# Weight quantisation by sign and magnitude masks on VectorE alone, one sum earlier, weight transposes three units earlier

## The diff under test

The thresholds at plus and minus become one cut on the magnitude. Bit masks on the 16-bit words of the bf16 weights part magnitude and sign; the magnitude is compared with the cut, multiplied by the scale, and the sign is put back with an OR. VectorE does all steps for all three tiles; GpSimd's share and the second cut go. Tile 0's sum of magnitudes is taken in two halves inside the prologue's last block, and its scales ahead of turn 0. The units that hold each step move, as do the transposes (unit 22 to 19) and the two steps after them. `quantised_last` and `ternary_made` are dropped. The cut diff:

```diff
-        w_cut = sb("w_cut", [P, 3, 2, 32])
+        w_cut = sb("w_cut", [P, 3, 32])
...
@@ -363,10 +363,11 @@
 
         AT_ATTN3, AT_WO, AT_LN2, AT_H2 = 1, (2, 3), 6, (7, 8)
         AT_ATTN = (9, 17, 25)
-        AT_TOP, AT_BOUNDS = 28, 30
-
-        AT_TERNARY = ((0, 1, 2, 3, 4), (5, 9, 10, 11, 12), (13, 14, 17, 18, 19))
-        AT_W = 22
+        AT_TOP, AT_BOUNDS = 26, 28
+
+        AT_QUANTISE = ((0, 1, 2, 3, 4), (6, 7, 8, 9, 10), (13, 14, 15, 16, 18))
+        AT_SCALES = (None, 5, 12)
+        AT_W = 19
         AT_FFN = (10, 11, 12, 13, 14, 15, 16, 18, 19, 21, 22, 23, 24, 26, 27, 28)
         AT_LEAVE = 21
         AT_RMS = (22, 30)
@@ -594,13 +595,6 @@
             for r in range(2):
                 weights_to_bf16(r)
 
-
-            for r in range(2):
-                pool.wait_ge(ternary_made, r + 1)
-                w, ternary, change = by_group(w_bf[:, r, :]), by_group(w_pos[:, r, :]), by_group(w_neg[:, r, :])
-                steps.then(nc.gpsimd.tensor_tensor(change, ternary, w, ALU.subtract))
-                nc.gpsimd.tensor_tensor(w, w, change, ALU.add).then_inc(quantised, 1)
-            pool.wait_ge(quantised, 2)
 
             def squares_step(i, s):
 
@@ -1002,7 +996,7 @@
                             ins = turn_in(dst[:, (4 * c + t) * P:(4 * c + t + 1) * P],
                                           src[:, 4 * (n % 2) + t, c * P:(c + 1) * P], ident_bf[:])
                 else:
-                    pe.wait_ge(quantised_last, 1)
+                    pe.wait_ge(quantised, 3)
                     src = w_bf[:, 2, :].rearrange("p (t h) -> p t h", h=H)
                     for hc in range(4):
                         for t in range(KC):
@@ -1291,9 +1285,17 @@
                 steps.then(v.tensor_reduce(flag_f[:], qn_ps[0:1, 0:HEADS], AX.X, ALU.min))
                 v.tensor_scalar(flag[:], flag_f[:], -1.0, 1.0, ALU.mult, ALU.add).then_inc(flag_made, 1)
 
+            def sum_magnitudes(r, groups):
+
+                w = w_bf[:, r, :].rearrange("p (g n) -> p g n", n=GROUP)
+                steps.done(v.tensor_reduce(w_sum[:, r, groups], w[:, groups, :], AX.X, ALU.add, apply_absolute_value=True))
+
             for i in range(BLOCKS):
                 if i:
                     largest_norms(i - 1)
+                if i == BLOCKS - 1:
+                    dve.wait_ge(stage_free, 1)
+                    sum_magnitudes(0, slice(0, 1024 // GROUP))
                 for grp in range(3):
                     if i == 0 and grp == 2:
                         ln_scale(tiles_of(2, BLOCKS - 2))
@@ -1308,6 +1310,7 @@
                         ins.then_inc(gates_made, 1)
                     split_low(i, grp)
                     if i == BLOCKS - 1 and grp == 1:
+                        sum_magnitudes(0, slice(1024 // GROUP, 2048 // GROUP))
                         make_flag()
             dve.wait_ge(split_made, 3 * BLOCKS)
             dve.wait_ge(normed_made, BLOCKS)
@@ -1362,40 +1365,36 @@
 
                 if r == 2:
                     dve.wait_ge(ffn_w_in[r], 16)
-                    v.tensor_copy(w_bf[:, r, :], w_stage[:, r % 2, :]).then_inc(stage_free, 1)
-                dve.wait_ge(stage_free, r + 1)
-                steps.then(v.tensor_reduce(w_sum[:, r, :], w_bf[:, r, :].rearrange("p (g n) -> p g n", n=GROUP), AX.X,
-                                           ALU.add, apply_absolute_value=True))
+                    steps.then(v.tensor_copy(w_bf[:, r, :], w_stage[:, r % 2, :]))
+                if r:
+                    dve.wait_ge(stage_free, 2)
+                    sum_magnitudes(r, slice(0, 2048 // GROUP))
+                steps.wait()
                 steps.then(v.tensor_scalar(w_scale[:, r, :], w_sum[:, r, :], 1.0 / GROUP, None, ALU.mult))
                 steps.then(v.tensor_scalar(w_scale[:, r, :], w_scale[:, r, :], 1e-8, None, ALU.max))
-
-                steps.done(v.tensor_scalar(w_cut[:, r, 0, :], w_scale[:, r, :], 0.5 + 2.0 ** -9, None, ALU.mult))
-                steps.wait()
-                v.tensor_scalar(w_cut[:, r, 1, :], w_scale[:, r, :], -(0.5 + 2.0 ** -9), None,
-                                ALU.mult).then_inc(scales_made, 1)
+                v.tensor_scalar(w_cut[:, r, :], w_scale[:, r, :], 0.5 + 2.0 ** -9, None, ALU.mult).then_inc(scales_made, 1)
 
             def quantise(r, op):
 
 
-                w, pos, neg = by_group(w_bf[:, r, :]), by_group(w_pos[:, r % 2, :]), by_group(w_neg[:, r % 2, :])
+                w, size, hat = w_bf[:, r, :], w_pos[:, r % 2, :], w_neg[:, r % 2, :]
 
                 def over_group(t):
                     return t.unsqueeze(2).to_broadcast([P, 2048 // GROUP, GROUP])
                 if op == 0:
                     dve.wait_ge(scales_made, r + 1)
-                    if r == 2:
-                        dve.wait_ge(quantised, 1)
-                    steps.done(v.tensor_tensor(pos, w, over_group(w_cut[:, r, 0, :]), ALU.is_gt))
+                    steps.then(v.tensor_scalar(size.bitcast(U16), w.bitcast(U16), MAGNITUDE, None, ALU.bitwise_and))
                 if op == 1:
-                    steps.then(v.tensor_tensor(neg, w, over_group(w_cut[:, r, 1, :]), ALU.is_lt))
+                    steps.then(v.tensor_tensor(by_group(size), by_group(size), over_group(w_cut[:, r, :]), ALU.is_gt))
+                    steps.done(v.tensor_scalar(hat.bitcast(U16), w.bitcast(U16), SIGN, None, ALU.bitwise_and))
                 if op == 2:
-                    steps.then(v.tensor_tensor(pos, pos, neg, ALU.subtract))
+                    steps.then(v.tensor_tensor(by_group(size), by_group(size), over_group(w_scale[:, r, :]), ALU.mult))
                 if op == 3:
-                    v.tensor_tensor(pos, pos, over_group(w_scale[:, r, :]), ALU.mult).then_inc(ternary_made, 1)
-                    if r == 2:
-                        dve.wait_ge(ternary_made, 3)
-                        steps.then(v.tensor_tensor(neg, pos, w, ALU.subtract))
-                        v.tensor_tensor(w, w, neg, ALU.add).then_inc(quantised_last, 1)
+                    steps.then(v.tensor_tensor(hat.bitcast(U16), hat.bitcast(U16), size.bitcast(U16), ALU.bitwise_or))
+                if op == 4:
+                    steps.then(v.tensor_tensor(hat, hat, w, ALU.subtract))
+                    v.tensor_tensor(w, w, hat, ALU.add).then_inc(quantised, 1)
+                    dve.wait_ge(quantised, r + 1)
 
             def bound_weights():
 
@@ -1559,11 +1558,11 @@
                                 finish(i, 1, stage)
                     if ffn:
                         continue
-                    for r, units in enumerate(AT_TERNARY):
-                        if u == units[0]:
+                    for r, units in enumerate(AT_QUANTISE):
+                        if u == AT_SCALES[r]:
                             scales(r)
-                        elif u in units:
-                            quantise(r, units.index(u) - 1)
+                        if u in units:
+                            quantise(r, units.index(u))
                     if u == AT_W - 1:
                         bound_weights()
                     if u == AT_TOP:
@@ -1581,6 +1580,7 @@
                             ins = v.tensor_copy(w_pr_t[:, 4 * (n - 4):4 * (n - 3), :].rearrange("p c n -> p (c n)"), src)
                         ins.then_inc(misc_free, 1)
 
+            scales(0)
             turn(0, False)
             for i in range(1, BLOCKS):
                 turn(i, True)
```

More of the change, by code:

```diff
@@ L35 @@
 I32 = mybir.dt.int32
+U16 = mybir.dt.uint16
 P = 128
@@ L62 @@
 TERNARY_SLACK = 1.3
+MAGNITUDE, SIGN = 0x7FFF, 0x8000
 class Steps:
@@ L311, in adaln_layer @@
         lent_free = sem("lent_free")
-        ternary_made = sem("ternary_made")
         quantised = sem("quantised")
-        quantised_last = sem("quantised_last")
         scales_made = sem("scales_made")
```

## The program it belongs to

```python
def ternary_quant(w_fp32, g=64):
    w = w_fp32.astype(bfloat16)
    w_g = w.reshape(-1, g)
    scale = clip(mean(abs(w_g), axis=-1, keepdims=True), 1e-08, None)
    q = clip(round(w_g / scale), -1, 1)
    w_hat = (q * scale).reshape(w.shape)
    return w + stop_gradient(w_hat - w)          # in bfloat16

h = layernorm(x) * (1 + ca) + sa                 # x: (2, 1024, 256)
x = x + ga * attention(h)                        # 16 heads of 16, 8 for keys and values
h = layernorm(x) * (1 + cb) + sb
gate, up = split(h @ ternary_quant(w_gate_up).T) # w_gate_up: (2048, 256)
hn = rms_norm(silu(gate) * up)
x = x + gb * (hn @ ternary_quant(w_proj).T)      # w_proj: (256, 1024)
```

## The kernel as it stood

| what | before |
|---|---|
| median of three runs | 442.3 us (442.17 to 442.6) |
| the profiled execution | 441.36 us, span 439.6 us |
| TensorE busy | 401.1 us (91%) |
| VectorE busy | 300.9 us (68%) |
| ScalarE busy | 301.7 us (69%) |
| GpSimd busy | 115.9 us (26%) |
| TensorE in 88 to 96 us, 96 to 104 us of the span | busy 5.29 us, granted clock 1.00; busy 3.60 us, granted clock 0.60 |

### One profiled run, no edit

The page is one execution under the profiler, slowest core; times in us unless marked ns, Lnnn a source line. Parts: engine busy times, 40 slices in busy tenths (PEclk is TensorE's granted clock), DMA queues, the critical chain, the costliest instruction groups (busy, mean ns, idle before and its releaser), DMA issues.

```text
span 439.6 us, 7404 instructions
## 1 busy us (share of the span) xinstructions
PE 401.1 (91%) x2764; PEld 171.4 (39%) x2764; DVE 300.9 (68%) x714; ACT 301.7 (69%) x378; POOL 115.9 (26%) x140
## 2 busy tenths in 40 slices
PE   7999959948999999999999999999999999999883
PEld 7565511101323233343232443432334434348442
DVE  4977489999545765577557665775576658667774
ACT  2445549976997977877979777779797787731440
POOL 3043006080000034143200432431004333400680
PEclk9899979997999999999999999999999999999996
DMA  8934772000000202020300000001000000010001
GB/s 263 348 111 144 236 169 95 0 18 1 19 19 1 54 1 55 0 57 1 97 6 19 2 19 0 19 2 66 1 0 1 1 2 1 1 48 1 1 1 48
DMA packets 17800, 21.24 MB, mean 48 GB/s; under 512 B 2016, under 2 KB 15072, under 8 KB 17760
## 3 DMA queue, kind: packets, MB, share of 16 engines
q1 hardware_dynamic: 16480, 18.62, 14.1%
q0 software_dynamic: 480, 1.57, 1.0%
q10 hardware_dynamic: 800, 0.53, 0.4%
HBM read 13.90 MB, written 6.82 MB: 47 GB/s over the span
## 4 chain that ended last, share of the span: by engine, by line
PE 61%; DVE 21%; ACT 10%; issue 5%; POOL 1%; DMA 1%; DVEq 0%; ACTq 0%; POOLq 0%
PE pv L913 19%; PE scores L900 10%; ACT probs L711 8%; PE ffn L953 7%; PE ffn L967 4%; PE scores L823 4%; DVE w_pos L1494 2%; PE ffn L843 2%; DVE w_neg L1491 2%; PE pv L823 2%; PE scores L1082 2%; DVE pv_squares L1450 1%; DVE w_neg L1218 1%; PE misc L930 1%; PE ffn L930 1%
## 5 line engine op out<-in xcount | busy, mean ns | idle before, releaser
L711 ACT ACTIVATE probs<-scores 128x1024 f32<-128x1024 f32 x235 | 231.4, 1043 | 61.8 <-PE scores L900 61.1
L913 PE MATMUL pv<-probs,v_all 128*32 128x512 f32 x1024 | 138.7, 614 | 7.4 <-DVE pv_squares L1450 7.2
L900 PE MATMUL scores<-q_wide_op,k_wide_op 48*128 48x512 f16 x470 | 89.4, 392 | 9.0 <-issue 4.3
L900 PEld LDWEIGHTS scores<-q_wide_op,k_wide_op 48*128 48x128 f16 x470 | 21.6, 93 | 129.8 <-ACT probs L711 103.3
L953 PE MATMUL ffn<-w_stage,w_gu_t 128*128 128x256 f16 x384 | 50.1, 273 | 6.1 <-DVE w_pos L1494 4.8
L615 POOL TENSOR_TENSOR w_neg<-w_pos 128x256 f32<-128x256 f32 x42 | 27.5, 655 | 93.0 <-DVE w_pos L1494 93.0
L1491 DVE SCALAR_TENSOR_TENSOR w_neg<-w_pos,ffn 128x256 f32<-128x256 f32 x48 | 20.2, 421 | 45.3 <-ACT w_pos L715 45.1
L953 PEld LDWEIGHTS ffn<-w_stage,w_gu_t 128*128 128x128 bf16 x384 | 33.8, 98 | 23.3 <-issue 18.3
L913 PEld LDWEIGHTS pv<-probs,v_all 128*32 128x32 f32 x1024 | 20.6, 109 | 38.9 <-issue 34.3
L1218 DVE TENSOR_TENSOR w_neg<-w_pos,w_neg 128x256 f16<-128x256 f32 x48 | 34.1, 710 | 1.6
L616 POOL TENSOR_TENSOR w_neg<-w_neg 128x256 f32<-128x256 f32 x42 | 33.1, 788 | 3.3
(11 more groups left out here) (218 smaller groups left out, 472.6 us busy)
## 6 DMA issues: line engine op xcount, KB each, us to landing
q_wide_op<-q_scratch SPq DMA_DIRECT2D x32, 96.0 KB, 2.3
k_wide_op<-k_scratch SPq DMA_DIRECT2D x16, 192.0 KB, 3.6
x_sb<-_attn_hidden_states_dram SPq DMA_DIRECT2D x4, 512.0 KB, 8.6
w_stage<-in_L_ffn_w_gate_up_dram SPq DMA_DIRECT2D x2, 1024.0 KB, 13.6
q_scratch<-probs SPq DMA_DIRECT2D x8, 256.0 KB, 2.9
out_dram<-w_stage POOLq DMA_DIRECT2D x6, 256.0 KB, 2.6
w_bf<-in_L_wmod_dram SPq DMA_DIRECT2D x1, 1024.0 KB, 9.1
q_scratch<-probs SPq DMA_DIRECT2D x8, 128.0 KB, 3.0
```

Source lines behind the costliest of these rows:

```text
L711: nc.scalar.activation(probs[:, u % RING, p], scores_bank(i, u, p)[:], ACT.Exp).then_inc(probs_made, 1)
L900: ins = mm(scores_bank(i, u, p)[:, e, :], k_op[rows, 2 * g + p, kt * P:(kt + 1) * P], q_op[rows, i % 2, 2 * g + p, :], start=True, stop=True)
L913: ins = mm(pv_ps[32 * h:32 * h + 32, :], v_all[:, i // 2, g, kt, h // 2, :], probs[:, u % RING, h // 2, h % 2, :], start=(kt == 0), stop=( ...
```

## A guess before measuring

ScalarE's exponentials pace turn 0 and late VectorE ends its longest wait, about 7 us on the path; a remaining wait costs 1 to 2 us, so a gain of about 5 us gives 437.2 us, range 434.8 to 441.0.

## On the chip

Faster: a run takes 1.4% less time than it did.

The kernel after takes 436.33 us (median of four runs, 435.64 to 436.56) where the kernel before took 442.24 us in the same comparison: a ratio of 0.9863 with a 95% interval of 0.9844 to 0.9882, about 5.9 us faster. The profiled execution took 436.56 us with a span of 434.8 us.

What follows compares the result with a forecast made beforehand.

Steps and rivals of the forecast that it cites:

- the longest wait: Turn 0, second quad: ready at 93.7 us, taken over by VectorE at 99.55; TensorE waits 6.74 us, ScalarE then 6.95.
- a gain would stay to the end: Turns behind turn 0 are bound by TensorE, so what is won of the about 7 us there should stay.
- The price of the masks: Two masks in a tile's quantisation on VectorE, priced between 0.6 and 1.23 us, 0.9 in the middle.
- 10.1 were forecast: A tile's quantisation on VectorE: two broadcast operations at 2.29 us, three plain at 1.23, two masks at 0.9: 10.1 us.
- The way to slower: Masks and OR run at 2.29 us; a tile takes 13.9 us, both quads some 6 us late, about 447 us; slower 0.06.
- 1.4 us late at the second quad: Turn 0: VectorE's work ahead of the second quad ends near 95.1 us, 1.4 us late, where it was 5.9 late.
- early enough at the first: Turn 0: tile 1's sum, scales and first three steps end at 78.1 us, in time for the first quad.
- 1 to 2 us that were allowed for: Turn 0, second quad: two exponentials go on during the shorter wait, which costs ScalarE about 1 to 2 us of the 7.
- The step that missed: Turn 0's earlier weight transposes cost the same per unit as before and bring little.
- its sum: Turn 0: of about 7 us lost at the second quad, 1 to 2 us remain, a gain of about 5 us.

## Looking back

### Why the prediction was right, and where it was not

The prediction was 437.2 us, 434.8 to 441.0, faster; the measurement is 436.33 us, from 442.24.

**What bounded turn 0.** The prediction said that the longest wait was TensorE's 6.74 us for VectorE at the second quad of heads, that ScalarE lost about 7 us there, and that a gain would stay to the end. This held. After the change TensorE waits 2.24 us, turn 0 falls from 74.06 to 69.76 us, and the 292.8 us from there to the first sum of squares near the end do not move.

**The main cause.** VectorE came late mostly because GpSimd made the last two steps of tiles 0 and 1 beside it. While GpSimd worked, four operations of 0.18 us on VectorE took 1.6 to 3.9 us, each until one of GpSimd's had ended. With GpSimd's share given to VectorE in the old kernel, and nothing else changed, the time was 438.29 us, 3.7 us below the kernel before, although VectorE got 4.9 us more work. With GpSimd's share put back into the new kernel the time was 440.42 us, 4.1 us above the kernel after, although VectorE had 4.9 us less. So by the medians some two thirds of the 5.9 us come from taking GpSimd out; in the profiles it is 2.4 of the 4.3 us that turn 0 gains. The rest of the change brings the second takeover of the bank forward by another 1.7 us (from 36.29 to 34.62 us after turn 0's first scores), and TensorE's wait there falls from 4.20 to 2.24 us. With tile 0's sum alone put back from the prologue to the head of turn 0, both takeovers came 1.1 us later, so 1.1 us of the 1.7 are the early sum's and 0.6 are left for the cheaper steps and their new units. What the early sum is worth in the time is not settled: without it the kernel took 436.97 us, within the spread of the runs.

**The price of the masks.** They were priced between 0.6 and 1.23 us, 0.9 in the middle; they took 0.69 us. The OR was priced as a plain operation of 1.23 us and took that. A tile took 9.8 us where 10.1 were forecast. The way to slower, by which the 16-bit operations run at the 2.29 us of the broadcast form, did not come about. The Trainium skill, "VectorE: DVE Perf Modes", section "Side-by-side: where the cycles go for N=2048 bf16", has 693, 1224 and 2293 ns for 2048 elements at four, two and one a cycle; the trace agrees with all three: 0.69 us for the masks on unsigned 16-bit words, 1.23 us for the OR on such words and for the plain bf16 operations, 2.29 us for the bf16 broadcast operations.

**How late VectorE still is.** The prediction had VectorE 1.4 us late at the second quad, and early enough at the first. TensorE was ready at 97.37 - 2.24 = 95.13 us and VectorE began at 96.51, 1.4 us late; at the first quad it sat idle for 1.23 us. ScalarE's idle time at the second quad was 1.37 us, within the 1 to 2 us that were allowed for.

**The step that missed.** The prediction said that weight transposes three units earlier cost the same per unit as before and bring little. Up to ScalarE's first exponential behind the second wait its sum held: the new kernel gets there 5.3 us sooner after turn 0's first scores, where about 5 us were forecast. From there to the end of turn 0 it gives 1.0 us back (32.85 us against 31.89), so that turn 0 gains 4.3 us. That is the cost of the early transposes: with them and the two steps behind them put back three units, and nothing else changed, this stretch took 31.30 and 31.78 us in two profiles, against 32.85 and 32.84. TensorE stands 0.78 us ahead of the second group of transposes, which comes so early that VectorE has not copied the first group out, and ScalarE then waits 0.76 us for scores. The time does not show it: it was 436.24 us with the old place and 436.33 us with the new. In both profiles of the old place the end of the kernel ran at half clock and took 1.7 us more; whether that goes with the place stays open.

**What the sum left out.** The prediction also left TensorE's clock out. In the profile before, TensorE ran on at half its clock (1.2 instead of 2.4 GHz; granted 0.60 from 96 to 104 us) after its wait of 6.74 us, and eight matmuls that take 1.07 us took 1.93; after the change the clock stayed at 1.00 and they took 1.07. That was not certain to happen: in the new kernel with the transposes put back, the same wait of 2.24 us was followed by full clock in one profile and by half clock in another, and from the end of the wait turn 0 took 32.73 and 34.01 us, 1.3 us apart.

**What was luck.** The time came out 0.9 us better than forecast although turn 0 gave 4.3 us and not 5. Nothing in the prediction accounts for the rest of the 5.9 us. The end of the kernel was 1.65 us shorter in the profile after, with TensorE's last matmuls at full clock instead of half, and the start 1.14 us longer; over all profiles of this study that start lay between 60.55 and 61.89 us, and at 61.20 and 61.89 us for one and the same program. Together these two ends give 0.5 us, and with turn 0 the 4.8 us between the two profiles. Where the other 1.1 us of the medians lie was not measured.

### What to carry to other kernels

When a small operation on VectorE takes ten times its usual time, look at what GpSimd runs at that moment, and whether both end together; work that GpSimd takes over can cost VectorE more than it saves. Here 4.9 us of work taken back by VectorE made it 2.5 us earlier at the takeover that TensorE waits for. In an engine that works in program order, sum what stands in its queue ahead of the piece that another engine waits for, and set it against the time at which that piece is wanted; busy shares show none of this, since VectorE's went from 68% to 67%. And work that is moved earlier has to be wanted earlier: the transposes moved up by three units lengthened the stretch that holds them by 1.1 to 1.5 us.

### What the runs showed of the hardware beyond that

GpSimd is held by VectorE as well. In the new kernel with GpSimd's share put back, its subtraction took 5.11 us when it began, at 82.92 us, inside a cast on VectorE (82.88 to 84.11 us), and 4.08 us when it began beside a reduction. In the kernel before the same two cases took 4.99 and 4.08 us.

The last matmuls ran at full or half clock without any change near them. TensorE's timelines of the kernel before and after show the same 1.19 us of idle time ahead of the first sum of squares, and then different lengths:

```profile
427.62 1.05 PE L1047 MATMUL pv<-ones,probs 128*128 128x1 f32 x8 [1.19 <-POOL probs L643]
428.54 0.86 PE L1098 MATMUL ffn<-w_pr_t,probs 128*128 128x256 bf16 x4
429.19 1.06 PE L1098 MATMUL misc<-w_pr_t,probs 128*128 128x256 bf16 x4
```

```profile
424.47 1.05 PE L1041 MATMUL pv<-ones,probs 128*128 128x1 f32 x8 [1.19 <-POOL probs L637]
425.39 0.60 PE L1092 MATMUL ffn<-w_pr_t,probs 128*128 128x256 bf16 x4
425.82 0.60 PE L1092 MATMUL misc<-w_pr_t,probs 128*128 128x256 bf16 x4
```

Of the eight profiles, the half clock stands in three at this place (the kernel before and both of the new kernel with the transposes put back to unit 22), with a last stretch of about 12 us against 10.3 to 10.4 us in the others. The place of the transposes alone does not decide it: the old kernel without GpSimd's share has them at unit 22 too and ended at full clock, in 10.4 us. Why the clock falls in some and not in others was not found.
